# Expert stage of a decoder layer: index words from ScalarE's queue, row numbers two to a word, gate/up products in four banks and four slots ahead

## The diff under test

1. The index words are loaded from ScalarE's queue, two slots ahead of their use, behind c_y(n-2). SP's `load` keeps only the transposing DMA and no longer waits for `nix_r`.
2. Row numbers are divided by 128 and packed two to a word (`ROW2`, radix 1024); SP and ScalarE each read one word for two slots (`row_pair`). VectorE makes the words in `copies`.
3. From slot 32 on the gate/up products use four banks (the two of before and `SC`) and `far_steps` issues gu(n+4) where gu(n+3) stood. `QUAD` is packed with other slots for that.
4. In the late loop `c_index` stands behind `c_glu`, as it does in the early slots.
5. ScalarE waits at slot 30 for the pads, the last rows and the second table, as SP does, since it loads the words of slot 32 there.

```
-            def load(n, q, first=False):
-                row = sp.value_load(TAB[0:1, ds(P + n, 1)], min_val=0, max_val=XS_ROWS - P)
+            def load(n, q, row, first=False):
                 if not first:
                     sp.wait_ge(s["cgu_mm"], n - (IN - 1))
-                    sp.wait_ge(s["nix_r"], n - (IN - 1))
                 sp.dma_start_transpose(XTS[q], xs_halves[ds(row, P), 0:2 * D]).then_inc(XTIN[q], 16)
-                sp.dma_start(META[:, q, :], xs_rows[ds(row, P), D:ROW]).then_inc(RINS[q], 16)
...
+        def row_pair(eng, t):
+            v = eng.value_load(ROW2[0:1, ds(t, 1)], min_val=0, max_val=LASTROW * (RADIX + 1))
+            return [nc.s_assert_within(r, 0, LASTROW) * P for r in (v % RADIX, v // RADIX)]
...
+                for q in range(0, IN, 2):
+                    rows = row_pair(sp, t * 2 + q // 2)
+                    load(t * IN + q, q, rows[0])
+                    load(t * IN + q + 1, q + 1, rows[1])
...
+                act.dma_start(META[:, q, :], xs_rows[ds(row, P), D:ROW]).then_inc(RINS[q], 16)
...
                     c_y(t * IN + (k - 2), (k - 2) % IN, t if k >= 2 else t - 1)
+                    if k % 2 == 0:
+                        rows = row_pair(act, t * 2 + k // 2 + 1)
+                    meta((k + 2) % IN, rows[k % 2])
...
+                if n == EARLY - 2:
+                    act.wait_ge(s["pads0"], 16 * (NEXP // 2 + 1))
+                    act.wait_ge(s["pads1"], 16 * (NEXP // 2))
...
+        GU4 = GUP + SC
+
+        def gu_bank(n, k):
+            return GUP[k % 2] if isinstance(n, int) and n < EARLY else GU4[k]
...
+            def far_steps(n, t, k, u):
+
+                four = pe.value_load(QUAD[0:1, ds(t, 1)], min_val=0, max_val=NEXP ** 4 - 1)
+                c_tg(n + 1, 1)
+                c_down(n, 0, four % NEXP)
+                c_gu(n + 4, k, u + 1, four // NEXP ** 2 % NEXP)
+                c_tg(n + 2, 0)
+                c_down(n + 1, 1, four // NEXP % NEXP)
+                c_gu(n + 5, k + 1, u + 1, four // NEXP ** 3)
...
+                dve.tensor_scalar(ROWF[0:1, n0:n1], rows[:, P + n0:P + n1], 1.0 / P, None, ALU.mult)
...
+                dve.scalar_tensor_tensor(out=ROW2[0:1, a0:a1], in0=two[:, a0:a1, 1], scalar=float(RADIX),
+                                         in1=two[:, a0:a1, 0], op0=ALU.mult, op1=ALU.add)
...
-                    c_gate(t * IN + k, k % 2)
-                    c_index(t * IN + k, k, t)
+                    c_gate(t * IN + k, k % 2, k)
                     c_gl(t * IN + (k - 1), (k - 1) % 2)
                     c_glu(t * IN + k, k % 2)
+                    c_index(t * IN + k, k, t)
```

More of the change, by code:

```diff
@@ L44 @@
 FAR = 1 << 20
+RADIX = 1024
+LASTROW = NEXP * CAP // P
 EPS = 1e-5
@@ L214, in build_decoder @@
         CWI = free(578 + 13 * NEXP, NEXP, I32)
+        ROWF = free(594 + 13 * NEXP, P)
+        ROW2 = free(594 + 13 * NEXP + P, P // 2, I32)
         w_flat = W16[:, :, :, :].rearrange("p n v w -> p (n v w)")
@@ L432, in _ @@
             with sp.Fori(EARLY // IN, NSLOT // IN) as t:
-                for q in range(IN):
-                    load(t * IN + q, q)
+                for q in range(0, IN, 2):
+                    rows = row_pair(sp, t * 2 + q // 2)
+                    load(t * IN + q, q, rows[0])
+                    load(t * IN + q + 1, q + 1, rows[1])
             for n in range(NSLOT // IN * IN, NSLOT):
-                load(n, n % IN)
+                if n % 2 == 0:
+                    rows = row_pair(sp, n // 2)
+                load(n, n % IN, rows[n % 2])
             full = sp.value_load(REAL[0:1, 0:1], min_val=TOPK * NTOK // P, max_val=NSLOT)
@@ L903, in c_y, with meta @@
                 act.activation(CY[:, k], YP[k % 2][:, 0:D], ACT.Copy, scale=1.0 / YS).then_inc(s["cy_r"], 1)
+            def meta(q, row):
+                act.dma_start(META[:, q, :], xs_rows[ds(row, P), D:ROW]).then_inc(RINS[q], 16)
+            for q in range(2):
+                act.wait_ge(SCT[q], 16 * TOPK * GT * EARLY_GROUPS // 2)
+            act.wait_ge(s["c_cp"], 2)
+            rows = row_pair(act, 0)
+            meta(0, rows[0])
+            meta(1, rows[1])
+            rows = row_pair(act, 1)
             c_tanh(0, 0)
+            meta(2, rows[0])
             c_tanh(1, 1)
             c_gh(0, 0)
+            meta(3, rows[1])
             for n in range(2, EARLY):
@@ L911, in _ @@
                 c_y(n - 2, (n - 2) % IN, (n - 2) // IN)
+                if n == EARLY - 2:
+                    act.wait_ge(s["pads0"], 16 * (NEXP // 2 + 1))
+                    act.wait_ge(s["pads1"], 16 * (NEXP // 2))
+                    for q in range(2):
+                        act.wait_ge(SCT[q], 16 * TOPK * TILES // 2)
+                    act.wait_ge(s["c_cp"], 4)
+                if n % 2 == 0:
+                    rows = row_pair(act, (n + 2) // 2)
+                meta((n + 2) % IN, rows[n % 2])
                 if n == 5:
@@ L1354, in _ @@
                     last_turn(0)
-            with pe.Fori(7, (NSLOT - 7) // IN) as t:
-                steps(t * IN + 2, t * 2 + 1, 2, t)
-                steps(t * IN + 4, t * 2 + 2, 0, t + 1)
+            n = EARLY - 2
+            four = pe.value_load(QUAD[0:1, n // 2:n // 2 + 1], min_val=0, max_val=NEXP ** 4 - 1)
+            c_tg(n + 1, 1)
+            c_down(n, 0, four % NEXP)
+            c_gu(n + 3, (n + 3) % IN, (n + 3) // IN, four // NEXP ** 2 % NEXP)
+            c_gu(n + 4, (n + 4) % IN, (n + 4) // IN, four // NEXP ** 3)
+            c_tg(n + 2, 0)
+            c_down(n + 1, 1, four // NEXP % NEXP)
+            c_gu(n + 5, (n + 5) % IN, (n + 5) // IN, expert(n + 5))
+            with pe.Fori(EARLY // IN, (NSLOT - 7) // IN) as t:
+                far_steps(t * IN, t * 2, 0, t)
+                far_steps(t * IN + 2, t * 2 + 1, 2, t)
+            far_steps(NSLOT - 7, (NSLOT - 7) // 2, (NSLOT - 7) % IN, (NSLOT - 7) // IN)
             c_tg(NSLOT - 4, 1)
             c_down(NSLOT - 5, 0, expert(NSLOT - 5))
-            c_gu(NSLOT - 2, (NSLOT - 2) % IN, (NSLOT - 2) // IN, expert(NSLOT - 2))
             c_tg(NSLOT - 3, 0)
@@ L1712, in copies @@
                 a0, a1 = n0 // 2, n1 // 2
+                two = ROWF[0:1, :].rearrange("p (t v) -> p t v", v=2)
+                dve.scalar_tensor_tensor(out=ROW2[0:1, a0:a1], in0=two[:, a0:a1, 1], scalar=float(RADIX),
+                                         in1=two[:, a0:a1, 0], op0=ALU.mult, op1=ALU.add)
                 b0, b1 = (0, a1 - 1) if first else (a0 - 1, a1 - 1)
```

41 lines of the change are left out of this document (26 added, 15 removed).

## What the kernel has to compute

```
logits = xt @ Wg.T + bg
top_vals, top_idx = jax.lax.top_k(logits, TOPK)            # TOPK = 2, NEXP = 16
rw = softmax(top_vals)
gu = xt @ Wgu[e] + bgu[e]                                  # 256 -> 512, gate and up interleaved
gate = minimum(gu[..., ::2], 7.0);  up = clip(gu[..., 1::2], -7.0, 7.0)
glu = gate * sigmoid(gate * 1.702)
out_e = ((up + 1.0) * glu) @ Wd[e] + bd[e]                 # 256 -> 256
out = sum over the two experts of out_e * rw
```

## Where the time went without the edit

| | us |
|---|---|
| device time, median of 3 (no profiler) | 670.28 |
| profiled execution, span from first to last instruction | 699.0 |
| first gate/up matmul of slot 33 | 533.43 |
| first gate/up matmul of slot 78, the last | 660.38 |
| VectorE's first operation of the last stage | 665.78 |

### One profiled run, no edit

The page is one execution under the profiler, slowest core; times in us unless marked ns, Lnnn a source line. Parts: engine busy times, 40 slices in busy tenths (PEclk is TensorE's granted clock), DMA queues, the critical chain, the costliest instruction groups (busy, mean ns, idle before and its releaser), DMA issues.

```text
span 699.0 us, 12908 instructions
## 1 busy us (share of the span) xinstructions
PE 551.6 (79%) x3216; PEld 294.1 (42%) x3217; DVE 479.4 (69%) x1334; ACT 328.5 (47%) x707; POOL 345.7 (49%) x455
## 2 busy tenths in 40 slices
PE   1896979778878788888879599978588999999910
PEld 0575534322434434334433245544244555555500
DVE  4577545857568685849675648868575777777796
ACT  3862753464687666656755133422232333333331
POOL 4757440442865866676774513445532333333353
PEclk9999988759999998979997779999999999999955
DMA  9912000039101010100010112355553333333398
GB/s 312 297 41 24 0 5 0 1 110 302 46 3 34 32 47 21 41 21 34 29 54 8 62 31 68 86 91 136 149 148 77 90 82 70 82 88 91 99 377 295
DMA packets 93415, 62.61 MB, mean 90 GB/s; under 512 B 68338, under 2 KB 78710, under 8 KB 93240
## 3 DMA queue, kind: packets, MB, share of 16 engines
q1 hardware_dynamic: 85352, 44.12, 23.5%
q0 software_dynamic: 6864, 16.86, 7.1%
q10 hardware_dynamic: 1152, 1.06, 0.5%
HBM read 27.97 MB, written 25.56 MB: 77 GB/s over the span
## 4 chain that ended last, share of the span: by engine, by line
PE 32%; DVE 21%; SPq 15%; issue 13%; ACT 8%; another core or an unknown queue 4%; DMA 4%; POOL 3%; ACTq 0%; DVEq 0%; POOLq 0%
SPq L416 8%; PE bank L1154 7%; PE bank L968 4%; SPq L417 3%; PE bank L1170 3%; SPq L412 3%; DVE AR L1559 2%; PE bank L957 2%; ACT AR L803 2%; DVE X L1880 2%; DVE MX L1547 2%; PE bank L995 2%; PE bank L1015 2%; DMA X<-in_x 2%
## 5 line engine op out<-in xcount | busy, mean ns | idle before, releaser
L665 POOL DMA_INDIRECT y_rows<-AR,CST x79 | 77.2, 977 | 152.3 <-ACT AR L903 142.1
L892 ACT ACTIVATE AR<-AR 128x256 f32<-128x256 f32 x79 | 32.9, 417 | 148.8 <-DVE AR L1788 120.1
L543 POOL TENSOR_TENSOR W<-STG,W 128x512 f16<-128x512 f32 (+1 forms) x48 | 55.5, 1162 | 55.5 <-ACT W L706 53.5
L622 POOL DMA_INDIRECT xs_rows<-AR,SLOT x64 | 63.3, 988 | 36.6 <-issue 19.5
L1559 DVE RECIPROCAL AR<-bank 128x512 f32<-128x512 f32 x16 | 53.7, 3355 | 25.7 <-PE bank L1154 25.3
L803 ACT ACTIVATE AR<-bank 104x1024 f32<-104x1024 f32 (+1 forms) x48 | 48.4, 1022 | 46.1 <-PE bank L1138 23.0
L1547 DVE TENSOR_REDUCE MX<-bank 128x8 f32<-128x616 f32 x64 | 48.5, 794 | 27.5 <-PE bank L1103 14.8
L1804 DVE TENSOR_TENSOR AR<-bank,AR 128x256 f16<-128x256 f32 x79 | 33.6, 425 | 34.8 <-ACT AR L896 31.8
L1788 DVE TENSOR_SCALAR AR<-bank 128x256 f32<-128x256 f32 x79 | 33.3, 422 | 29.9 <-PE bank L1295 24.3
L1154 PE MATMUL bank<-AR,VCUR 104*32 104x512 f32 (+1 forms) x256 | 40.9, 744 | 13.8 <-issue 10.0
L1302 PE MATMUL bank<-ID,AR 128*128 128x128 f32 x158 | 33.0, 291 | 21.6 <-DVE AR L1799 15.9
(11 more groups left out here) (249 smaller groups left out, 1413.9 us busy)
## 6 DMA issues: line engine op xcount, KB each, us to landing
W<-in_wexp SPq DMA_DIRECT2D x16, 768.0 KB, 5.6
W<-y_rows SPq DMA_DIRECT2D x8, 1024.0 KB, 14.7
X<-in_x SPq DMA_DIRECT2D x4, 1024.0 KB, 12.7
out<-X SPq DMA_DIRECT2D x8, 512.0 KB, 8.6
CST<-in_cst SPq DMA_DIRECT2D x1, 1309.0 KB, 9.1
CST<-xs_rows SPq DMA_DIRECT2D x79, 1.0 KB
y_rows<-AR,CST POOLq DMA_INDIRECT x79
xs_rows<-STG SPq DMA_DIRECT2D x9, 129.0 KB
```

Source lines behind the costliest of these rows:

```text
L543: pool.tensor_tensor(w[:, 1], STG[:, q], w[:, 0], ALU.subtract).then_inc(s["w_split"], 1)
L622: pool.indirect_dma_start(xs_rows, bass.IndirectOffsetOnAxis(ap=SLOT[:, par, k, j:j + 1], axis=0), RB[:, par, j, :], None, bounds_check=XS ...
L665: pool.indirect_dma_start(y_rows, bass.IndirectOffsetOnAxis(ap=NIX[:, k:k + 1], axis=0), CY[:, k, :], None, bounds_check=TOPK * NTOK - 1, ...
```

## Forecast, written ahead of the run

SyncE's queue was taken to bound the late loop. Gains of 12.2 (loop) and 4.5 (turn) less 0.6 (table words) made 16.1 us of span, scaled to 15.4: 655 us from 670.28, range 648 to 666.

## Measured

New time over old: 0.9877, so faster.

The changed kernel takes **662.54 us** (median of 4 runs, 660.92 to 663.52) against 670.28 (median of 4, 670.08 to 670.82): a ratio of 0.9877, interval 0.9849 to 0.9905, so 1.2% faster. The forecast was 655. The time of a run is about 2 us longer than its span (661.61 for the span of 659.4 shown here).

A forecast was written before the change was run, and what follows sets the result against it.

The forecast's parts named there:

- What bounds the kernel: Late loop: SyncE's queue sets the pace at 2.85 us a slot; the change cuts its need to 2.07.
- Late loop, 12.2 us: Slots 33 to 78: 45 slots fall from 2.82 to 2.55 us each, a gain of 12.2 us.
- ScalarE: Late loop: added queue work makes every other tanh 0.2 us late, within a spare of 0.3 to 0.4.
- The rival of the bare queue: Late loop: ScalarE's added work lies uncovered, a slot takes 3.44 us, 693 us in all; chance 0.06.
- VectorE: Late loop: with the index behind glu it needs 2.44 us a slot, 0.05 to spare under TensorE.
- The turn, 4.5 us: Early to late, slots 29 to 33: 16.1 us fall to 10.4 to 11.6; 4.5 us gain taken.
- Table words, 0.6 us: Second `copies` on VectorE: three more small operations of about 0.2 us each, a loss of 0.6 us.
- End, 0 plus or minus 1.5: Last three slots and VectorE's last stage: no gain or loss, plus or minus 1.5 us.
- Scaling: Whole sum: 16.1 us of traced span times 0.959 for runs without the profiler, 15.4 us.
- the rival of a slower loop: Late loop: ScalarE or VectorE becomes the limit at 2.65 to 2.75 us a slot, 661 to 665.5; chance 0.18.
- The better case: Whole kernel at 641 to 649 us: floor of 2.49, 5.7 from the turn, or shorter last stage; chance 0.08.
- the floor of 2.49: Late loop: TensorE's own work where it waits for nothing, 2.49 us a slot; the loop would gain 14.9 us.

The follow-up runs named there:

- (1): The changed kernel with three slots of lead and two banks as before; 666.87 us, ratio 0.9951 to the kernel before.
- (2): The kernel before with the four banks and four slots ahead alone, both queues as before; 678.53 us, ratio 1.0144 to the kernel before.
- experiment 10: The changed kernel with TensorE's late loop written out instead of a hardware loop; 661.73 us, ratio 0.9891 to the kernel before.
- second trace: The kernel before, unchanged, profiled once more; 667.90 us, span 666.1 against 699.0 in the first, stretched execution.
- (5): The changed kernel with two lookups of plain row numbers for each packed word, on SyncE and ScalarE; 668.38 us, ratio 0.9991 to the kernel before.
- (4): The changed kernel with the late loop's index between gate and gl again; 664.29 us, ratio 0.9892 to the kernel before.
- (9): The changed kernel with the gate/up product of slot 78 also four slots ahead; 663.81 us, ratio 0.9902 to the kernel before.

## Looking back

### Why the prediction was right in sign and 7.5 us too low

- **What bounds the kernel: right.** SyncE's queue. Relieved of it (1), a slot falls from 2.83 to 2.70; with it in place (2), four slots of lead bring nothing. Its own need was put at 2.07 us a slot, at 1.9 at the least; between 544 and 600 us it waited 14.5 us for TensorE, which leaves about 1.9.
- **Late loop, 12.2 us: right in kind, 2.9 too large.** From slot 33 to 78 it gave 9.3 (127.4 to 118.1). The step that failed is the factor: 45 slots at 2.55. The steady slot is 2.58, of which the turn of TensorE's own loop, 0.35 us in each fourth step, was overlooked, and experiment 10 removed it; that is 1.4 us. The rest, 1.5, is that the loop's pace doesn't hold to the last slot: the lead that is built up at slot 34 (1.1 us) costs 2.9 at slot 78, less 0.4 that the loop before was slower in its second trace.
- **ScalarE: right, and as narrow as laid out.** Every other tanh was late, by about 0.2 us as forecast, and one more lookup for each pair of slots cost 0.10 us a slot (5). ScalarE's lookups took 0.29 us in the median; the floor of about 0.6 us that the Trainium skill gives ("DMA: Bandwidth & Descriptors", section "Latency and other measured facts") is again not seen. The rival of the bare queue (693 us) did not come. The layout is not all of it: in experiment 10, with ScalarE's queue unchanged, tanh was late in three slots of 22 between 545 and 600 us, and by 0.1 us at most, so ScalarE's work alone does not make the lateness.
- **VectorE: right.** The index word's place was worth 1.1 us at most (4).
- **The turn, 4.5 us: wrong by 3.3.** It gave 1.2 at most. The step that failed is "From 517.34 to 533.43 are 16.1 us for four slots": that is a number of the stretched execution. In the second trace the four slots take 11.7, which leaves 1.3 down to the 10.4 that the prediction took for the best case; 10.5 came out. Even this is not shown to be the relief of the queues: experiment 2, with both queues as before, took 10.6 us for the four slots and waited 0.2 us for rows, so the 0.93 of the second trace may be that execution's own.
- **Table words, 0.6 us: not seen.** Slots 0 to 29 take 96.4 against 96.3.
- **End, 0 plus or minus 1.5: wrong, 4.1 us lost.** 0.4 of it lies before the last stage and 3.7 in it. "SyncE reaches its first read no later relative to VectorE", said as a reason for no loss, was the way to one: it reaches it 7 us earlier, VectorE's stage runs without a gap, GpSimd's last scatter is shut out, and its adds come behind VectorE instead of beside it. What makes GpSimd wait or not is open in part: seven traces of eleven show the scatter held. "The order of the last three slots keeps its three-slot lead" was true of the order and no help: with a fourth slot there (9) the last stage begins only 0.2 us earlier.
- **Scaling.** The sum was cut by 0.959 for all parts alike. The loop was not stretched at all (127.0 and 127.4 us for 45 slots), so its gain should have stood whole. This took 0.5 us too much off the gain, which happened to be towards the measured time.

In sum the trace gives 9.3 for the loop, 1.2 for the turn and 0.4 ahead of the stage, less 0.1 and less 4.1: 6.7 us of span instead of 16.1. The result lies in the range of 648 to 666, at the place of the rival of a slower loop; but the slot was 2.58, not 2.65 to 2.75, and the time went elsewhere. That it lies in the range is in part luck: three misses of 2.9, 3.3 and 4.1 us all went the same way, and the last, the end, was not in the forecast's picture at all. The better case was also mis-sized: the floor of 2.49 and 5.7 us from the turn make 651 us by the prediction's own sum, so that 641 to 649 asked for a shorter last stage besides.
